# The fill of a transformer pipeline: signals per load, later MLP weights, transfers from two queues, and constant products on TensorE

**Trace summary.** The page is one execution under the profiler, slowest core; times in us unless marked ns, Lnnn a source line. Parts: engine busy times, 40 slices in busy tenths (PEclk is TensorE's granted clock), DMA queues, the critical chain, the costliest instruction groups (busy, mean ns, idle before and its releaser), DMA issues.

```text
span 970.0 us, 19597 instructions
## 1 busy us (share of the span) xinstructions
PE 894.4 (92%) x6686; PEld 734.2 (76%) x6687; DVE 588.7 (61%) x1365; ACT 318.2 (33%) x634; POOL 359.3 (37%) x451
## 2 busy tenths in 40 slices
PE   4789999999999999999999788989999999999995
PEld 3578877987898789878988688989976555555553
DVE  5576768777777767776777447525424555544554
ACT  3144244424342443234334325534421111111110
POOL 3041334233323323232333300742025565666553
PEclk9799999999999999999999789999999999999999
DMA  7021322313131313122212124999222232222221
GB/s 191 18 44 34 104 61 34 77 47 73 32 76 43 76 32 76 43 62 46 64 46 51 42 94 131 165 186 291 65 75 73 84 85 87 87 87 82 80 80 40
DMA packets 67708, 76.72 MB, mean 79 GB/s; under 512 B 9873, under 2 KB 53586, under 8 KB 67666
## 3 DMA queue, kind: packets, MB, share of 16 engines
q1 hardware_dynamic: 59682, 55.64, 23.5%
q0 software_dynamic: 7984, 20.53, 7.4%
HBM read 45.79 MB, written 21.96 MB: 70 GB/s over the span
## 4 chain that ended last, share of the span: by engine, by line
PE 53%; issue 14%; DVE 12%; POOL 12%; ACT 3%; DMA 3%; SPq 1%; DVEq 0%; POOLq 0%; ACTq 0%
PE bank L1182 11%; PE bank L1183 10%; PE bank L1184 10%; PE bank L1206 6%; PE bank L1231 4%; PE bank L1249 3%; POOL x2b L494 3%; PE bank L1221 3%; PE bank L1482 3%; DVE st L822 2%; DMA x3t<-scratch_xt 2%; PE bank L1257 2%; POOL hh L499 2%; DVE xm L1149 2%; DVE xm L1144 2%
## 5 line engine op out<-in xcount | busy, mean ns | idle before, releaser
L1482 PE MATMUL bank<-ew,qt 128*128 x312 | 140.5, 593 | 0.8 <-ACT qt L684 0.6
L822 DVE TENSOR_TENSOR st<-bank,cs 128x512 f32<-128x512 f32 x128 | 82.4, 685 | 40.3 <-PE bank L1206 38.8
L1482 PEld LDWEIGHTS bank<-ew,qt 128*128 128x128 f32 x312 | 56.2, 190 | 57.2 <-issue 57.2
L1182 PE MATMUL bank<-w_hi,ht_hi 128*128 128x256 f32 x256 | 78.5, 307 | 10.8 <-ACT ot L615 10.8
L1182 PE MATMUL bank<-sx_hi,sgu_hi 128*128 128x256 f32 x256 | 74.4, 291 | 8.5 <-DVE act_x L989 6.1
L1499 PEld LDWEIGHTS bank<-ew,st 128*128 128x128 f32 x312 | 58.4, 190 | 30.7 <-issue 24.6
L451 POOL TENSOR_TENSOR ht_lo<-ht_x,ht_hi 128x512 fp32r<-128x512 f32 x64 | 80.7, 1297 | 0.9 <-ACT ht_hi L609 0.9
L1499 PE MATMUL bank<-ew,st 128*128 x312 | 74.6, 382 | 3.5 <-DVE st L1115 3.5
L1182 PE MATMUL bank<-y2t_hi,w_hi 128*128 128x256 f32 x256 | 76.6, 299 | 1.3 <-DVE y2t_lo L863 1.2
L1183 PE MATMUL bank<-sx_hi,sgu_lo 128*128 128x256 f32 x256 | 73.9, 289 | 0.0
L1184 PE MATMUL bank<-sx_lo,sgu_hi 128*128 128x256 f32 x256 | 73.8, 288 | 0.0
(11 more groups left out here) (208 smaller groups left out, 2370.2 us busy)
## 6 DMA issues: line engine op xcount, KB each, us to landing
qx<-q_hl SPq DMA_DIRECT2D x128, 64.0 KB, 2.4
xin<-in_L_attn_inputs SPq DMA_DIRECT2D x16, 256.0 KB, 2.7
xr<-in_L_attn_inputs SPq DMA_DIRECT2D x16, 256.0 KB, 3.2
scratch_hy<-hh SPq DMA_DIRECT2D x16, 256.0 KB, 2.2
scratch_xn<-xm SPq DMA_DIRECT2D x16, 256.0 KB, 2.7
scratch_xt<-x3t SPq DMA_DIRECT2D x16, 256.0 KB, 3.1
scratch_hy<-xin SPq DMA_DIRECT2D x16, 256.0 KB, 3.4
ew<-in_L_ffn_rt_gate SPq DMA_DIRECT2D x8, 512.0 KB, 11.6
```

The costliest lines, as they stand in the source:

```text
L822: nc.vector.tensor_tensor(st[j % 4][:, :, :], (S0, S1)[j % 2][:, :].rearrange("p (h n) -> p h n", h=G), causal.rearrange("p (a n) -> p a n ...
L1182: mm(dst, a[0], b[0], start=start, stop=False)
L1482: ins = mm(bank[2 * par + a][:, :], xst[par][:, c, :], w[:, c, :], start=(c == 0), stop=(c == KC - 1))
```

**Old kernel.**

| what | value |
|---|---|
| median of 3 runs | 981.55 us (972.6 to 982.63) |
| profiled execution | 971.83 us, span 970.0 us |
| mean granted TensorE clock | 0.981 |
| busy: PE, DVE, POOL, ACT | 92%, 61%, 37%, 33% |
| PE in the first two fortieths of the span | 0.4 and 0.7 busy |
| chain that ended last | PE 53%, issue 14%, DVE 12%, POOL 12%, ACT 3%, DMA 3% |
| fp32 products of 512 columns, L1482 (two records for one call) | 312 records, 140.5 us busy |
| step 0: two masks of a round (L822) | 1.29 us |
| step 0: PE idle ahead of the transposes of `av`, and ahead of the output projection | 0.88 us, 0.97 us |

**Computes.**

```python
def attn(x):                       # 16 heads of 16, MLP 1024
    h = lni(x, ln1_scale, ln1_bias)
    q, k, v = h @ wq, h @ wk, h @ wv
    pq, pk = relu(q) + 1e-3, relu(k) + 1e-3
    kv = cumsum(pk outer v, axis=tokens)
    o = (pq . kv) / (pq . cumsum(pk))          # causal, per head
    x = o @ wo + x
    y = lni(x, ln2_scale, ln2_bias)
    return x + gelu(y @ w1 + b1) @ w2 + b2
def ffn(x):                        # 8 experts, top 1, inner 512
    e = argmax(x @ gate_w); s = sigmoid(max(x @ gate_w))
    return swiglu(x, shared) + swiglu(x * s, expert[e])
x = x + ln(attn(ln(x)))
x = x + ln(ffn(ln(x)))
```

**Change tried.** The six first loads get their own semaphores (`cs_ld`, `wq_ld`, `wk_ld`, `wv_ld`, and `c_load` for the two vectors), and the two vectors are issued behind wq. `wqkv` is split into halves in three parts. w1 and w2 are issued after step 0's expanding transfers and are split later. Of these eight transfers ScalarE's queue issues four in step 0. The memset of `qx` moves to the start of GpSimd's program, and those of `vx` and `sx` to VectorE. VectorE does the first `in_norm` after the low halves. TensorE multiplies constants (`warm`) in six places of the start and of step 0. The counts of `w_hi` and `w_lo` move with it; the hunks with only such counts or names are left out below.

```diff
...
@@ -249,7 +249,7 @@
         yshv = hy_d[:, D:2 * D].rearrange("(s u p) d -> s p u d", u=2, p=P)
-        C_LOADS, W_LOADS = 6, 8
+        C_LOADS, W_LOADS = 2, 6
         def pick(v, k):
@@ -280,13 +280,14 @@
             load_x(0, 0, 0)
-            sp.dma_start(cs[:, :], cst[:, 0:C_TILE]).then_inc(s_["c_load"], 16)
-            for src, dst in ((ln1s, ln1s_c), (ln1b, ln1b_c)):
-                with nc.allow_non_contiguous_dma(reason="a vector into a column per chunk"):
-                    sp.dma_start(dst, src.rearrange("(c p) -> p c", p=P)).then_inc(s_["c_load"], 16)
-            for i, w in enumerate((wq, wk, wv)):
+            sp.dma_start(cs[:, :], cst[:, 0:C_TILE]).then_inc(s_["cs_ld"], 16)
+            for i, (n, w) in enumerate((("wq_ld", wq), ("wk_ld", wk), ("wv_ld", wv))):
                 sp.dma_start(wqkv_raw[:, :, i * D:(i + 1) * D],
-                             w.rearrange("(c p) h m -> p c (h m)", p=P)).then_inc(s_["c_load"], 16)
+                             w.rearrange("(c p) h m -> p c (h m)", p=P)).then_inc(s_[n], 16)
+                if i == 0:
+                    for src, dst in ((ln1s, ln1s_c), (ln1b, ln1b_c)):
+                        with nc.allow_non_contiguous_dma(reason="a vector into a column per chunk"):
+                            sp.dma_start(dst, src.rearrange("(c p) -> p c", p=P)).then_inc(s_["c_load"], 16)
             load_x(1, 1, 0)
@@ -295,8 +296,10 @@
             def later_weights():
-                sp.dma_start(w1_raw[:, :, :], w1.rearrange("(c p) n -> p c n", p=P)).then_inc(s_["w_load"], 16)
-                sp.dma_start(w2_raw[:, :, :], w2.rearrange("(c p) n -> p c n", p=P)).then_inc(s_["w_load"], 16)
+                sp.dma_start(w1_raw[:, :, :], w1.rearrange("(c p) n -> p c n", p=P)).then_inc(s_["w1_ld"], 16)
+                sp.dma_start(w2_raw[:, :, :], w2.rearrange("(c p) n -> p c n", p=P)).then_inc(s_["w2_ld"], 16)
+
+            def gate_weights():
                 sp.dma_start(gw_s[:, :, :], gw.rearrange("(c p) n -> p c n", p=P)).then_inc(s_["w_load"], 16)
@@ -320,10 +323,12 @@
                         sp.wait_ge(s_["pe_sc"], 4 * k)
-                    for h in range(8):
+                    for h in range(8 if late(k, 1) else 4):
                         r = slice(h * DH, (h + 1) * DH)
...
                                      q_hl[r, :, :, :].rearrange("p a g (u n) -> p (a g u) n", u=2).bitcast(F32)).then_inc(s_["expanded"], 16)
+                if not late(k, 1):
+                    later_weights()
                 if ahead:
@@ -339,15 +344,15 @@
                                  x3t[par][:, :, :].rearrange("p a n -> p (a n)")).then_inc(p_["xt_s"][par], 16)
-            later_weights()
-            sp.wait_ge(s_["pool_c"], 5)
+            gate_weights()
+            sp.wait_ge(s_["pool_c"], 1)
             sp.wait_ge(s_["zeroed"], 1)
...
                 if k == 2:
-                    sp.wait_ge(s_["w_lo"], 4)
+                    sp.wait_ge(s_["w_lo"], 6)
                     shared_load()
...
@@ -414,12 +419,8 @@
             nc.gpsimd.memset(eps_x[:, 1, :], EPS_Z).then_inc(s_["small_c"], 1)
-            nc.gpsimd.memset(vx[:, :, :, :], 0.0).then_inc(s_["pool_c"], 1)
-            nc.gpsimd.memset(sx[0][:, :, :, :], 0.0).then_inc(s_["pool_c"], 1)
-            nc.gpsimd.memset(sx[1][:, :, :, :], 0.0).then_inc(s_["pool_c"], 1)
+            nc.gpsimd.memset(qx[:, :, :, :, :, :].bitcast(F32), 0.0).then_inc(s_["pool_c"], 1)
             pool.wait_ge(s_["small_c"], 5)
-            pool.wait_ge(s_["pool_c"], 1)
-            nc.gpsimd.memset(vx[:, :, :, DH:DH + 1], 1.0).then_inc(s_["pool_c"], 1)
             def rsqrt(which, eps, stats, n, rs, rnd):
@@ -463,8 +464,6 @@
             rsqrt_x(0)
-            pool.wait_ge(s_["lnx"], 6)
-            nc.gpsimd.memset(qx[:, :, :, :, :, :].bitcast(F32), 0.0).then_inc(s_["pool_c"], 1)
             for k in range(4):
@@ -552,6 +551,11 @@
                 act_hi(s, par, 3)
+            def qkv_hi(i):
+                c = slice(i * D, (i + 1) * D)
+                act.wait_ge(s_[("wq_ld", "wk_ld", "wv_ld")[i]], 16)
+                split_hi(wqkv[0][:, :, c], wqkv_raw[:, :, c])
+
             def split_hi(hi, x):
@@ -568,13 +572,19 @@
                     nc.scalar.activation(x1_h[:, :, :], x1_x[:, :, :], ACT.Copy).then_inc(s_["x1t_done"], 1)
+                    if not late(k, 1):
+                        qkv_hi(2)
                     act.wait_ge(s_["qt_done"], k + 1)
...
                     if not late(k, 1):
-                        act.wait_ge(s_["w_load"], 16 * W_LOADS)
-                        split_hi(wo_p[0][:, :, :], wo_raw[:, :, :])
+                        act.wait_ge(s_["pool_c"], 1)
+                        hold(act, s_["ql_done"], 1)
+                        for h in range(4, 8):
+                            r = slice(h * DH, (h + 1) * DH)
+                            act.dma_start(qx[r, :, :, :, h % G, :].rearrange("p a g u n -> p (a g u) n").bitcast(F32),
+                                          q_hl[r, :, :, :].rearrange("p a g (u n) -> p (a g u) n", u=2).bitcast(F32)).then_inc(s_["expanded"], 16)
                 if m:
@@ -593,8 +603,10 @@
                     if not late(k, 1):
+                        act.wait_ge(s_["w_load"], 16 * W_LOADS)
+                        split_hi(wo_p[0][:, :, :], wo_raw[:, :, :])
+                        act.wait_ge(s_["w1_ld"], 16)
                         split_hi(w1_p[0][:, :, :], w1_raw[:, :, :])
-                        split_hi(w2_p[0][:, :, :], w2_raw[:, :, :])
                 if m:
@@ -624,6 +636,9 @@
                     o_copy(1)
+                    if not late(k, 1):
+                        act.wait_ge(s_["w2_ld"], 16)
+                        split_hi(w2_p[0][:, :, :], w2_raw[:, :, :])
                 if b:
@@ -636,9 +651,8 @@
                     nc.scalar.activation(att_h[:, :, :], two(R1), ACT.Copy).then_inc(s_["att_done"], 1)
-            act.wait_ge(s_["c_load"], 16 * C_LOADS)
-            act.wait_ge(s_["pool_c"], 4)
-            split_hi(wqkv[0][:, :, :], wqkv_raw[:, :, :])
+            for i in range(2):
+                qkv_hi(i)
             for k in range(4):
@@ -866,6 +880,12 @@
                 nc.vector.tensor_tensor(w[1][:, :, :], raw[:, :, :], w[0][:, :, :].bitcast(F32), ALU.subtract).then_inc(s_["w_lo"], 1)
+            def qkv_lo(i):
+                c = slice(i * D, (i + 1) * D)
+                dve.wait_ge(s_["w_hi"], i + 1)
+                nc.vector.tensor_tensor(wqkv[1][:, :, c], wqkv_raw[:, :, c], wqkv[0][:, :, c].bitcast(F32),
+                                        ALU.subtract).then_inc(s_["w_lo"], 1)
+
             def q(k):
...
...
...
@@ -966,10 +986,13 @@
                     q_lo(k + 1)
-            dve.wait_ge(s_["pool_c"], 4)
+            nc.vector.memset(vx[:, :, :, :], 0.0).then_inc(s_["dve_c"], 1)
+            nc.vector.memset(sx[0][:, :, :, :], 0.0).then_inc(s_["dve_c"], 1)
+            nc.vector.memset(sx[1][:, :, :, :], 0.0).then_inc(s_["dve_c"], 1)
+            dve.wait_ge(s_["dve_c"], 3)
+            nc.vector.memset(vx[:, :, :, DH:DH + 1], 1.0).then_inc(s_["dve_c"], 1)
             ca = in_stats(0, 0, 0)
             in_z(ca, 0, 0)
-            in_norm(ca, 0, 0)
             def x3_lo(s, par, src=None):
@@ -991,19 +1014,23 @@
                         sh_act_lo(s, par, j - 1)
+            dve.wait_ge(s_["cs_ld"], 16)
             dve.wait_ge(s_["c_load"], 16 * C_LOADS)
             nc.vector.tensor_scalar(ln1s_c, ln1s_c, (1 + EPS_INNER) ** -0.5, None, ALU.mult).then_inc(s_["ln1s"], 1)
-            split_lo(wqkv, wqkv_raw, 1)
+            for i in range(2):
+                qkv_lo(i)
             lo(x1_l, x1_x, x1_h, "x1t_done", 1, "x1l_done")
+            qkv_lo(2)
+            in_norm(ca, 0, 0)
             q(0)
             q_lo(0)
-            dve.wait_ge(s_["pool_c"], 4)
+            dve.wait_ge(s_["pool_c"], 1)
             for k in range(4):
...
                 if k == 0:
-                    split_lo(w1_p, w1_raw, 3)
+                    split_lo(w1_p, w1_raw, 5)
                 if k == 3:
-                    dve.wait_ge(s_["w_hi"], 5)
+                    dve.wait_ge(s_["w_hi"], 7)
                     nc.vector.tensor_tensor(sgu[1][:, :, :, :], sgu_raw[:, :, :, :], sgu[0][:, :, :, :].bitcast(F32),
...
@@ -1283,6 +1310,11 @@
                 return ins
+            def warm(bk, n):
+
+                for _ in range(n):
+                    mm(bk[:, :], ident, cs[:, 0:512], start=True, stop=True)
+
             def z_turn(k):
@@ -1308,10 +1340,10 @@
             def step(k, par, f, m, b, ahead):
-                if not late(k, 1):
-                    pe.wait_ge(s_["w_lo"], 1)
                 if f:
                     pe.wait_ge(s_["x1l_done"], k + 1)
+                    if not late(k, 1):
+                        pe.wait_ge(s_["w_lo"], 2)
                     if late(k, 1):
@@ -1322,6 +1354,8 @@
                     kv(1, R2, 1).then_inc(s_["pe_k"], 1)
+                    if not late(k, 1):
```

(35 more changed lines are left out.)

**Forecast.** The change was taken to act only on the serial pipeline fill, about the first 45 us, with TensorE 92% busy afterwards. 3 + 2.5 + 3 - 1.8, about 7 us from 981.55, gave 974.5, lowered for scatter to 973 us, range 962 to 979.

**After the run.** Run time stayed within half a per cent, down by 0.45%.

| | before | changed |
|---|---|---|
| median, 15 runs each | 977.98 us (970.26 to 982.63) | 971.39 us (966.48 to 976.9) |
| ratio | | 0.9955, 95% interval 0.9934 to 0.9977 |
| profiled execution, its span | 971.83 us, 970.0 us | 971.39 us, 969.6 us |
| mean granted TensorE clock | 0.981 | 0.984 |

The changed kernel is faster by 0.45%, about 4.4 us (2.2 to 6.5), by the ratio. The ratio is not the quotient of the two medians, which stand 6.6 us apart (0.9933, at the edge of the interval), so the gain is known to some 2 us only. The executions of either kernel scatter by 10 to 12 us, and the two that were profiled lie 0.4 us apart: the pair of spans alone would have shown no gain. It has to be read stage by stage.

The account below looks back on a forecast made before the run.

Parts of the forecast that it names:

- the fill is a serial path whose gain comes off the end: Pipeline fill, about the first 45 us: the path is serial, so time saved there comes off the end one for one.
- The sum of 7 us: Whole kernel: 3 + 2.5 + 3 - 1.8, about 7 us off 981.55 us, hence 974.5.
- The start: First stretch up to q: separate signals and the early memset could ready q 4 us earlier; counted as 3 us.
- a delay of q: First stretch: the two constant products behind the transposes may delay q; part of counting 3 us instead of 4.
- The fear that GpSimd's early memset and VectorE's new memsets hold each other: Very start: if GpSimd's memset holds VectorE's new ones, the first statistics start some 2 us later.
- The expanding transfers: Step 0, first issue to landing, 7.1 us: issuing four and four on two queues saves about 2.5 us.
- The score rounds: Four rounds of scores and masks in step 0: full instead of half clock shrinks 13.3 us to about 10, 3 us.
- a slower outcome: Fill: memsets block VectorE, products run at half clock, issues delay the key copy; 4 us longer, 986 us; over 1% slower 0.04.
- The cost of the late constant products: Ahead of attention transposes and output projection: each pair, about 1.8 us, adds about 0.9 us, 1.8 in all.

**Why the prediction was right, and where it was not.**

The main cause of the gain is that the pipeline's fill ends earlier. The changed kernel finished step 0 5.9 us earlier (GpSimd's addition of b2 started at 43.46 us instead of 49.33) and was still 5.6 us ahead in step 15 (536.21 against 541.76). With all constant products taken out of the changed kernel, that lead was 2.8 us, and the kernel took 968.89 us against 971.22 of the kernel before in the same series, ratio 0.9966 (0.9946 to 0.9986). So by the profiles about half of the gain comes from the separate signals, the early memset and the transfers, and the other half from the clock that the constant products hold up. This split rests on one profile of each kernel: another profile of the same steps stood at 537.35 us in step 15, 1.1 us later. The times don't resolve it. The median of 15 runs fell from 977.98 to 971.39 us, and the ratio is 0.9955 (0.9934 to 0.9977), or 4.4 us.

- That the fill is a serial path whose gain comes off the end: right. The 16 steps kept the lead within 0.4 us. The forecast of 973 us was 1.6 us above the median of 971.39, inside the range of 962 to 979. That it lies so close is in part luck, since it started from 981.55 us, the median of three runs, and 15 runs of the same kernel gave 977.98. The sum of 7 us is above every measure of the gain: 4.4 us by the ratio, 5.6 by the trace, 6.6 by the medians.
- The start, 3 us: 4.2 us by the trace. The first expanding transfer was issued at 14.47 us instead of 18.70. z's transposes began at 6.97 us instead of 8.67, ScalarE's first x1 at 8.12 instead of 10.98, and the q products ran at full clock from their start (12 products in 1.6 us, 2.9 before). Without the constant products VectorE took q over at 13.60 us, with them at 12.32, and in the kernel before at 16.48. So signals and memset alone gave 2.9 us, as forecast, and the products, which the forecast feared as a delay of q, gave 1.3 more. The fear that GpSimd's early memset and VectorE's new memsets hold each other, and the first statistics with them, did not come true: GpSimd's memset of 3.51 us and VectorE's of 0.91 and 0.48 us ran side by side from 1.0 us, and the statistics started when x landed, at 3.55 us. In the kernel before, GpSimd's memset of 3.71 us had held the second of VectorE's two xn operations, 3.68 us instead of the first one's 0.41 (shortest, median and longest of the two, in ns):

```profile
L729 DVE TENSOR_SCALAR xn<-xin,mv_x,rs_xz x2: 408/2044/3679, 6.8 to 7.1; 128x256 f32<-128x256 f32 x2
```

  The Trainium skill, in "SBUF — State Buffer", section "Who interferes with whom", says that `tensor_scalar` can enter a mode with two ports, in which it contends with GpSimd, and that an instruction with at most one SBUF input outside such modes does not contend. Both observations agree with that; in which mode xn ran, no run here shows.
- The expanding transfers, 2.5 us: 1.7 us by the trace, 5.4 us from first issue to first scores instead of 7.1. What this is worth at the end stays open. With all eight issued from one queue again, step 0 was 1.3 us longer but step 15 only 0.2 us later, and with w1 and w2 loaded early 1.6 and 0.1 us (one profile each). Step 1 took 34.1 us in the changed kernel and 32.5 in both of these, since the clock fell (to 0.67 at 46 to 50 us) only in the first, though TensorE's wait ahead of it was 2.39 us in all three. It fell behind the same wait with the masks in order and with the expert loads spread too. Whether the two edits keep the clock up there, or chance did, isn't shown.
- The score rounds, 3 us: the step that failed. From the first scores to the last product with the masks, 13.3 us became 12.7, 0.6 us. The clock did stay at 1.00. But the first two masks began at 23.48 us with their scores done at 20.8, because z and xn of step 1 stood ahead of them in VectorE's order, and their statistics came late: the key copy on ScalarE waited behind four transfer issues until 17.20 us, with the keys turned at 15.7. The forecast took the rounds as scores and masks alone and didn't follow what else VectorE had before the first mask. It named the late key copy only as part of a slower outcome, and its sum gave that nothing. With z, xn and the low half of wo moved into the gaps behind masks 1, 3 and 5, the second scores started at 22.84 us instead of 24.82 and the rounds took 10.5 us, 2.8 us less than in the kernel before. Step 15 was 2.1 us earlier, and the kernel took 964.76 us against 971.22 before, ratio 0.9916 (0.9884 to 0.9949). With all transfers on one queue the key copy ran at 15.77 us, and VectorE was ready for the first masks 0.53 us before their scores were there.
- The cost of the late constant products, 1.8 us: 1.4 us. From the last product with the masks to the output projection, 4.3 us became 5.6. Each pair was 1.72 us in a gap of 0.9 to 1.0 us.

By the trace the terms are 4.2 + 1.7 + 0.6 - 1.4 = 5.1 us at the output projection, against 3 + 2.5 + 3 - 1.8 expected; 0.7 us more came up to the addition of b2. That a start which was underrated made up for part of the rounds is luck.

Why did the profiled pair differ by 0.4 us only (970.0 and 969.6)? Between step 15 and the first scatter of routed rows the kernel before took 195.3 us and the changed one 199.2, with 19.2 and 25.2 us of ScalarE's waits for x3t tiles, and 1.3 us more went in the last tiles. That this is scatter more than a price of the change is supported, not shown. Four variants of the changed kernel took 194.9, 193.2, 194.6 and 194.8 us for the same stretch. And for every kernel that was timed several times the ratio agrees, within its interval of some 2 to 3 us, with the lead at step 15: 4.4 us against 5.6 for the changed kernel, 4.6 against 4.4 with the expert loads spread, 8.2 against 7.6 with the masks in order, 3.3 against 2.8 without constant products. Against it stands that with the expert loads spread the changed kernel was again the longer one there, 199.7 us against 197.4. A price of 1 to 2 us isn't ruled out. Nor was it settled which transfer makes the scatter. The waits for x3t don't order the runs: the kernel without constant products had 22.0 us of them and the shortest stretch, 193.2. With the expert loads spread over more steps the kernel before had 5.7 us of them and took 972.76 us against 972.24, ratio 1.0006 (0.9979 to 1.0033), the executions still lay 11 us apart, and a wait of 11.2 us for the routing table stood there.

**What to carry to other kernels.**

Before counting a faster stage, list everything that each engine has in its program ahead of the next step of the chain: here four transfer issues ahead of a key copy, and z and xn ahead of two masks, took back about 2 us of a forecast gain of 3. Products on constants paid where TensorE would have waited anyway, and cost their excess where the gap was shorter than they were (1.72 us in gaps of 0.9 to 1.0). When executions scatter by more than the effect, compare marks in the trace stage by stage, and profile one program twice to see how far the marks themselves move (1.1 us here).

**What was not expected of the hardware.**

- Whether the granted clock falls after a wait of about 2 us isn't settled by the wait's length in these traces. After 2.10 us of idle time the following products kept full speed in one profile (16 products in 0.65 us), and after 1.96 us they fell to half in another of the same step (1.08 us). The two steps 0 differed by 1.2 us for it. In step 1 a wait of 2.38 or 2.39 us stood in five profiles. Of the products behind it, the eight of one kind (`qt` by `sx`) took 1.91, 1.71 and 1.57 us in three of them, where the clock fell, and 1.05 in the other two.
- Constant products issued to keep the clock can themselves run at half clock in the path: two calls took 1.98 us at full clock, and 3.67 us in a profile where TensorE had been idle for 2.36 us just before the scores ahead of them.
- A later end of step 0 was given back in step 1 in two variants. The additions of b2 in steps 0 and 1 started at 44.79 and 77.26 us with all expanding transfers on one queue, at 45.02 and 77.51 with w1 and w2 loaded early, and at 43.46 and 77.56 in the changed kernel, where alone of the three the clock fell at 46 to 50 us.
